# A decoder layer on one core: self-attention rebuilt with queries on the partitions

**Profile.** The page is one execution under the profiler, slowest core; times in us unless marked ns, Lnnn a source line. Parts: engine busy times, 40 slices in busy tenths (PEclk is TensorE's granted clock), DMA queues, the critical chain, the costliest instruction groups (busy, mean ns, idle before and its releaser), DMA issues. The chain is left out here.

```text
span 2092.8 us, 28125 instructions
## 1 busy us (share of the span) xinstructions
PE 1949.1 (93%) x9384; PEld 1580.5 (76%) x9384; DVE 1388.7 (66%) x2197; ACT 1117.1 (53%) x1561; POOL 685.5 (33%) x610
## 2 busy tenths in 40 slices
PE   6898988989898986999999999999999999999898
PEld 5787777777777875898777887777877789777576
DVE  5767676767766677046887468874578755788655
ACT  4444444444435343345777547776467764777721
POOL 3655656565656553130000410003200022010241
PEclk9999999999999998999999999999999999999999
DMA  3101000000101012330000210001100012200220
GB/s 132 51 10 40 19 31 25 25 25 25 40 10 40 11 71 76 152 95 18 8 16 16 67 31 8 16 16 57 41 4 16 16 49 66 101 16 8 70 88 31
DMA packets 54114, 85.74 MB, mean 41 GB/s; under 512 B 5748, under 2 KB 38900, under 8 KB 53110
## 3 DMA queue, kind: packets, MB, share of 16 engines
q1 hardware_dynamic: 54008, 84.37, 12.6%
HBM read 65.42 MB, written 18.93 MB: 40 GB/s over the span
## 5 line engine op out<-in xcount | busy, mean ns | idle before, releaser
L1090 PE MATMUL b_o_ps<-b_pr,b_v 128*97 128x512 f32 (+1 forms) x1440 | 376.8, 395 | 7.6 <-DVE b_pr L947 6.7
L1077 PE MATMUL b_s<-b_q,b_kt 97*128 97x512 f32 (+1 forms) x1440 | 375.0, 394 | 2.0 <-DVE b_v L1189 2.0
L947 DVE TENSOR_TENSOR b_pr<-b_pf,b_pr 128x1024 fp32r<-128x1024 f32 (+1 forms) x256 | 310.5, 1213 | 75.2 <-ACT b_pr L941 75.2
L1196 DVE TENSOR_REDUCE b_mx<-b_m 128x1 f32<-128x1024 f32 (+1 forms) x256 | 286.6, 1120 | 109.7 <-PE b_m L1050 108.4
L1090 PEld LDWEIGHTS b_o_ps<-b_pr,b_v 128*97 128x97 f32 (+1 forms) x1440 | 232.0, 163 | 109.6 <-ACT b_pr L941 7.5
L1147 ACT ACTIVATE b_pf<-b_s 128x1024 f32<-128x1024 f32 (+1 forms) x256 | 247.5, 967 | 124.0 <-PE b_s L1077 118.3
L1077 PEld LDWEIGHTS b_s<-b_q,b_kt 97*128 97x128 f32 (+1 forms) x1440 | 262.7, 185 | 64.8 <-DVE b_v L1189 2.7
L324 PE MATMUL a_ring<-a_xt,w_a 128*128 128x512 f32 x1152 | 286.4, 398 | 12.9 <-DVE a_xt L510 9.4
L941 ACT ACTIVATE b_pr<-b_pf 128x1024 fp32r<-128x1024 f32 (+1 forms) x256 | 257.7, 1007 | 47.0 <-PE b_o_ps L1090 43.3
L1239 POOL TENSOR_TENSOR b_y<-b_recs,b_o 96x512 f32<-96x512 f32 x32 | 41.9, 1309 | 691.3 <-ACT b_recs L1162 691.3
L324 PEld LDWEIGHTS a_ring<-a_xt,w_a 128*128 128x128 f32 x1152 | 214.2, 191 | 59.7 <-issue 12.1
(11 more groups left out here) (128 smaller groups left out, 2800.6 us busy)
## 6 DMA issues: line engine op xcount, KB each, us to landing
...
```

The costliest lines, as they stand in the source:

```text
L947: dve.tensor_tensor(pr[0:rows, k % 2, LO, 0:n], pf[0:rows, k % 2, 0:n], f(pr[0:rows, k % 2, HI, 0:n]), ALU.subtract).then_inc(p_lo.sem, 1)
L1077: mm = pe.matmul(ps_s[k % 2][0:rows, i * BANK:(i + 1) * BANK], kt[:, a, kv, t0:t0 + rows], q[:, kv % 2, m, hp * BANK:(hp + 1) * BANK], sta ...
L1090: mm = pe.matmul(ps_o[0:HD2 + 1, :], v[0:rows, a, t, g // 2, :], pr[0:rows, k % 2, m, i * BANK:(i + 1) * BANK], start=t == 0 and s == 0, s ...
L1196: dve.reduce_max(mx[:, g % 2, t, half:half + 1], ps_m[:, 0:MAXW[half][1]], X).then_inc(mx_made.sem, 1)
```

**Timings so far.**

| | us |
|---|---|
| device time, median of 3 runs (2098.42 to 2100.96) | 2099.32 |
| span of the profiled execution, first to last instruction | 2092.8 |
| self-attention ahead of the loop (to the first step of body 1) | 39.24 |
| seven bodies of the loop, from 39.24 to 723.29 | 684.05 |
| the eighth body, to the start of the last `add` at 807.18 | 83.89 |
| from there to the end of the span | 1285.6 |

**Task.**

```python
qkv = hidden_states @ w_qkv
q, k, v = jnp.split(qkv, [Q_SIZE, Q_SIZE + KV_SIZE], axis=-1)
...
q, k = _apply_rope(q, k, cos, sin)
qg = q.reshape(B, N_KV_HEADS, N_KV_GROUPS, T, HEAD_DIM)
att = jnp.einsum('bkgtd,bksd->bkgts', qg, k) * SCALING
att = jnp.where(causal, att, -jnp.inf)
att = jax.nn.softmax(att, axis=-1)
y = jnp.einsum('bkgts,bksd->bkgtd', att, v)
...
return y @ w_o
...
x = _layernorm(x + _L0_attn_ref(x, L0_attn_w_qkv, L0_attn_w_o), axis=-1)
x = _layernorm(x + _L0_xattn_ref(x, ctx_4096, ...), axis=-1)
x = _layernorm(x + _L0_ffn_ref(x, ...), axis=-1)
```

**Modification.** Self-attention's middle is rebuilt; projections, output products, rotary arithmetic and the other three stages compute the same as before.
- Scores are computed once, with the queries on the partitions, one head at a time (`s.h`, h from 0 to 15 over sequences and heads): three matmuls of 128 columns for the first 128 queries and three of 256 for the others, into one bank `ps_s`. `max`, `ones` and `shift` are gone.
- `tops` on DVE now scales the scores, adds the mask, writes the sum to SBUF (`masked_s`) and takes the extreme per query. `exp` on ACT takes two exponentials per head from SBUF, with the extreme as its bias and the row's sum as an accumulator. `rec` on DVE takes the reciprocal of two numbers per query row. `scale` on POOL multiplies the weights by it, two instructions per head. `mask` is gone.
- `tp.h` on PE transposes the weights, three transposes of 128 by 128 into one bank `ps_t`; ACT and DVE split them from PSUM (`hi_p`, `lo_p`).
- `pv.u` holds the six matmuls with V alone. Its bank `ps_y` is split straight from PSUM, by ACT (`hi_y`) and DVE (`lo_y`). `norm` and `low_y` are gone.
- `rope` on DVE is two steps, `cos` and `rsum`, that stand apart in the order. The ring has five banks and holds `proj` and `wo`.
- x is staged in a region of its own, shared with y, and the orders of all engines are written anew. Ahead of the loop there now stand also four `s` and two `tp`.

The core of the diff:

```diff
-        proj.1.4 max.1.0 proj.1.5 scores.0 vtr.1 proj.1.0 max.1.1 pv.0 proj.1.1 scores.1 max.1.2 proj.1.2
...
+        proj.1.4 tp.2 s.4 pv.0 proj.1.0 tp.3 s.5 proj.1.1 tp.4 s.6 pv.1 proj.1.5 tp.5 s.7 proj.1.2 vtr.1
...
-RINGED = ("proj", "max", "wo")
-RING = 3
-
-READS = {"vtr": "proj", "vt": "proj", "vhi": "proj", "vlo": "proj", "swap": "proj", "rope": "proj", "tops": "max",
-         "add": "wo"}
+RINGED = ("proj", "wo")
+RING = 5
+
+READS = {"vtr": "proj", "vt": "proj", "vhi": "proj", "vlo": "proj", "swap": "proj", "cos": "proj", "add": "wo"}
...
+        top, total, rec = (sb(f"a_{k}", [P, HEADS, 2]) for k in ("top", "total", "rec"))
+        masked_s = sb("a_ms", [P, 2, 3 * P])
+        p = sb("a_p", [P, 3, 3 * P])
+        pr = sb("a_pr", [P, 2, 2, 2, 3 * P], F32R)
+        y_mem = nc.sbuf_base
+        st.enter_context(nc.sbuf_tensor("a_y_mem", [P, 2 * 2 * GRP * T], F32))
+        y = nc.alloc_sbuf_tensor_at("a_y", [P, 2, 2, GRP, T], F32R, offset=y_mem)
+        staged = nc.alloc_sbuf_tensor_at("a_staged", [P, NHALF * C, HALF], F32, offset=y_mem)
 
         ring = [st.enter_context(nc.psum_tensor(f"a_ring{i}", [P, BANK], F32)) for i in range(RING)]
...
+        ps_s = st.enter_context(nc.psum_tensor("a_s", [P, BANK], F32))
+        ps_t = st.enter_context(nc.psum_tensor("a_t", [P, BANK], F32))
+        ps_y = st.enter_context(nc.psum_tensor("a_y_ps", [P, BANK], F32))
...
+            return staged[:, i, :], lambda part: xt[:, part, c, n * HALF:(n + 1) * HALF]
...
+                if 0 <= k < RING:
+                    s, value = left(ringed_first[k - RING][0], 0)
+                    pe.wait_ge(s.sem, value)
+                    before, ahead = ringed[k - RING]
+                    s, value = left(before, g0 - 1 + ahead)
+                    pe.wait_ge(s.sem, value)
+                elif k >= RING - FIRST:
+                    before, ahead = recent[-RING]
...
+                    if (n, t) == (0, TILE_K):
...
+            def scores(h, g):
+                b, n, q0 = h // GRP, h // (2 * GRP), h // GRP % 2 * T
+                pe.wait_ge(rope_lo.sem, rope_lo.at(g, n * NR + h % GRP + 2))
+                pe.wait_ge(mx_made.sem, mx_made.at(g, 2 * h))
                 for qt in range(2):
...
                     for i, (a, m) in enumerate(PARTS):
...
+                        mm = pe.matmul(ps_s[:, seen_by(qt)], qk[:, a, n, 1 + h % GRP, q0 + qt * P:q0 + (qt + 1) * P],
+                                       qk[:, m, n, 0, q0:q0 + (qt + 1) * P], start=i == 0, stop=i == 2)
                 mm.then_inc(s_made.sem, 1)
+
+            def turn_weights(h, g):
+                pe.wait_ge(scaled.sem, scaled.at(g, 2 * h + 2))
+                pe.wait_ge(p_lo.sem, p_lo.at(g, h))
+                for i in range(3):
+                    mm = pe.transpose(ps_t[:, i * P:(i + 1) * P], p[:, h % 3, i * P:(i + 1) * P], idf[:])
+                mm.then_inc(t_made.sem, 1)
 
             def values(u, g):
                 b = u // 2
                 pe.wait_ge(v_lo.sem, v_lo.at(g, b // 2 + 1))
...
+                pe.wait_ge(p_lo.sem, p_lo.at(g, 2 * u + 2))
+                pe.wait_ge(y_lo.sem, y_lo.at(g, u))
+                out = ps_y[:].rearrange("p (h q) -> p h q", h=2)
                 for kt in range(2):
                     for i, (a, m) in enumerate(PARTS):
...
+                        mm = pe.matmul(out[:, :, kt * P:T], v[:, b // 2, a, 2 * (b % 2) + kt, :],
+                                       pr[:, u % 2, m, :, kt * T:T + kt * P], start=kt == 0 and i == 0,
                                        stop=kt == 1 and i == 2, skip_group_check=True)
...
+                    act.wait_ge(pv_done.sem, pv_done.at(g, u + 1))
+                    act.activation(y[:, b % 2, HI, 2 * hp:2 * hp + 2, :].rearrange("p h q -> p (h q)"), ps_y[:],
                                    ACT.Copy).then_inc(y_hi.sem, 1)
...
+                    h = arg[0]
+                    act.wait_ge(mx_made.sem, mx_made.at(g, 2 * h + 2))
+                    act.wait_ge(t_made.sem, t_made.at(g, h - 2))
+                    for qt in range(2):
+                        s = act.activation(p[:, h % 3, seen_by(qt)], masked_s[:, h % 2, seen_by(qt)], ACT.Exp,
+                                           bias=top[:, h, qt:qt + 1], scale=-1.0, accum_out=total[:, h, qt:qt + 1])
+                    s.then_inc(exp_done.sem, 1)
+                elif kind == "hi_p":
+                    h = arg[0]
+                    act.wait_ge(t_made.sem, t_made.at(g, h + 1))
+                    act.wait_ge(pv_done.sem, pv_done.at(g, h // 2 - 1))
+                    act.activation(pr[:, h // 2 % 2, HI, h % 2, :], ps_t[:, 0:3 * P], ACT.Copy).then_inc(p_hi.sem, 1)
...
+                elif kind == "rsum":
+                    r = arg[0] * NR + ROPED.index(arg[1])
+                    dve.wait_ge(was_turned.sem, was_turned.at(g, r + 1))
+                    dve.wait_ge(was_cos.sem, was_cos.at(g, r + 1))
+                    dve.tensor_tensor(roped[:, r % 2, :], roped[:, r % 2, :], swapped[:, r % 2, :], ALU.add)\
+                       .then_inc(rope_sum.sem, 1)
...
+                    h = arg[0]
+                    dve.wait_ge(s_made.sem, s_made.at(g, h + 1))
+                    dve.wait_ge(exp_done.sem, exp_done.at(g, h - 1))
                     dve.sem_inc(held.sem, 1)
                     for qt in range(2):
...
+                        dve.tensor_tensor_reduce(masked_s[:, h % 2, seen_by(qt)], ps_s[:, seen_by(qt)],
+                                                 msk[:, qt, 0:(qt + 1) * P], -SCALE_A, -NEG, ALU.add, ALU.min,
+                                                 top[:, h, qt:qt + 1]).then_inc(mx_made.sem, 1)
+                elif kind == "rec":
+                    h = arg[0]
+                    dve.wait_ge(exp_done.sem, exp_done.at(g, h + 1))
+                    dve.reciprocal(rec[:, h, :], total[:, h, :]).then_inc(recips.sem, 1)
+                elif kind == "lo_p":
+                    h = arg[0]
+                    dve.wait_ge(p_hi.sem, p_hi.at(g, h + 1))
+                    dve.tensor_tensor(pr[:, h // 2 % 2, LO, h % 2, :], ps_t[:, 0:3 * P],
+                                      f(pr[:, h // 2 % 2, HI, h % 2, :]), ALU.subtract).then_inc(p_lo.sem, 1)
+                elif kind == "lo_y":
                     u = arg[0]
                     b, hp = u // 2, u % 2
...
+                    dve.wait_ge(y_hi.sem, y_hi.at(g, u + 1))
+                    dve.tensor_tensor(y[:, b % 2, LO, 2 * hp:2 * hp + 2, :].rearrange("p h q -> p (h q)"), ps_y[:],
+                                      f(y[:, b % 2, HI, 2 * hp:2 * hp + 2, :].rearrange("p h q -> p (h q)")),
+                                      ALU.subtract).then_inc(y_lo.sem, 1)
...
+                elif kind == "scale":
+                    h = arg[0]
+                    pool.wait_ge(recips.sem, recips.at(g, h + 1))
                     pool.sem_inc(held.sem, 1)
...
+                    for qt in range(2):
+                        seen = p[:, h % 3, seen_by(qt)]
+                        pool.tensor_scalar(seen, seen, rec[:, h, qt:qt + 1], None, ALU.mult).then_inc(scaled.sem, 1)
```

222 lines of the change are left out of this document (53 added, 169 removed).

**Estimate beforehand.** PE was taken as the bound: a body of 78.3 work + 2.0 + 1.7 waits = 82 us. 59 + 7 × 82 + 66 = 699 us against 807.2, so 108 less than 2099.3: 1991 us, range 1965 to 2062.

**Outcome.** Run time went down by 4.0%.

The changed kernel takes 2014.58 us (median, 2012.04 to 2015.41); the kernel before, timed beside it, 2100.14 (2098.42 to 2101.1). The ratio is 0.9598, with a 95% interval of 0.9583 to 0.9614: 85.6 us faster. The forecast was 1991, with a range of 1965 to 2062; the sign and the range hold, and 23.6 us of the forecast gain did not come.

A forecast was written before the change was run, and what follows sets the result against it.

The forecast's parts named there:

- PE sets the pace: Loop body: PE bounds it before and after; 97.7 us a body, 13.1 of them lost, becomes 82.
- PE's steps: PE's work in a body falls from 84.6 to 78.3 us, ends 77 and 81, scores 9.9 and transposes 4.3.
- The other engines: Loop body: POOL about 53 us with `scale` 0.85 a head, ACT about 52, DVE below 78.
- the third rival: POOL becomes the bound and the kernel is slower, if `scale` costs above 3.5 us a head; chance 0.09.
- The waits in the middle of the body: POOL's queue makes PE wait 0.5, 0.3, 0.8 us at `tp.8` to `tp.10`, `s.11` 0.4; 2.0 a body.
- The small waits: Of 4.7 us a body in small PE waits 1.7 stay, since DVE's splits no longer stand behind `rope`.
- The clock: The 1.7 us a body of low clock behind the 3.7 us output-product wait goes; near 0.5 only before the loop.
- Ahead of the loop: Loop starts at 59 us instead of 39.24 (52 to 62): `acc` wait delays `s.0`, then scores wait for projections' rope.
- The eighth body: Last body takes 66 us against 83.9: 62 for its lesser work plus 4 for lost cover.
- The rest: The span outside self-attention does the same work and stays at 1285.6 us.
- The waits come back: Rival: a head's six hops outlast their lead, PE loses 13.1 us a body, T (body time) 91.4, time 2066; chance 0.20.
- The transposes pipeline: PE transposes cost 0.09 us each; rival that they do not pipeline: body 87.3, time 2033, chance 0.06.

The follow-up runs named there:

- e_wide: Changed kernel with all six score matmuls of a head 256 columns wide instead of three of 128 and three of 256; ratio 0.9612 to the kernel before.
- c_tt: c_open with a head's two `scale` instructions on POOL made one two-input instruction of 384 columns; ratio 0.9413 to the kernel before.
- e_pool_order: Changed kernel with only orders moved in mid-body: on POOL `low_w` and `scale` interleaved, plus moves on ACT and DVE; ratio 0.9556 to the kernel before.
- e_scale_dve: Changed kernel with `scale` done on DVE right behind the reciprocal instead of on POOL; ratio 0.9586 to the kernel before.
- b_wo_free: Kernel before with `wo.0.0` later on PE, and `tops.2.2`, `add.0.0`, `tops.2.3` ahead of `norm.2` on DVE; ratio 0.9949 to the kernel before.
- e_acc: Changed kernel with DVE's wait for `acc` ahead of the loop moved from before the first `cos` to behind the last rope sum; ratio 0.9596 to the kernel before.
- e_start: Changed kernel with the five key and query projections gathered ahead of the first scores and the `acc` wait behind the rope sums; ratio 0.9533 to the kernel before.
- c_open: e_pool_order with a new order ahead of the loop, POOL's first steps there included; ratio 0.944 to the kernel before.
- b_wo_later: Kernel before with `wo.0.0` two `max` and one `scores` later on PE, its `add` accordingly later on DVE; ratio 1.0102 to the kernel before.
- e_rope_joined: Changed kernel with each `rsum` directly behind its `cos` in DVE's order of the body; ratio 0.9902 to the kernel before.
- e_ring4: Changed kernel with four ring banks for projections and output products instead of five; ratio 0.9609 to the kernel before.

**Why the prediction was right, and by how much it was off.**

The shortfall in the spans is 25.6 us: 2.2 ahead of the loop, 15.9 in seven bodies, 3.4 in the eighth, 4.1 in the stages behind. In time it is 23.6: the forecast added the 6.5 us by which the median lay above the profiled span of the kernel before, and here it lies 4.4 above. (A profiled run's own time is about 2 us above its span, in every run here; the rest is the difference between runs.)

**PE sets the pace: right.** It is busy 81.75 of 84.00 us. The body of the earlier trace rows and the one shown above differ by 13.0 us: PE's idle time falls from 8.3 to 2.25 us (6.0), the 1.7 us of low clock go, and PE's busy time at the full clock falls from 87.0 to 81.75 (5.3). So about six tenths of the gain are waits and clock that went, and four tenths are work; the forecast had 9.4 and 6.3, the same shares.

**PE's steps: one term was mis-sized, and its bound was wrong.** From start to start, less the waits, a body has 33.1 us of projections (33.0 was forecast), 22.6 of output products (22.0), 0.8 of `vtr` (0.7), 8.5 of `pv` (8.4), 4.3 of `tp` (4.3) and 12.4 of scores (9.9): 81.7 against 78.3, above the upper end of 81. The scores were taken from the row of the same shape, `vtr`, and bounded by 0.117; they cost 0.128, and 0.133 with a third more columns (e_wide). A row of the same shape but of another operand and type was not the nearest row; `max`, with `qk` as its weight, was, and even that was no upper end. The 84.6 us for the body before came out low in the same way: its steps, counted like this and at the full clock, take 87.2, since the prediction took each price from one of the cheapest rows (`max` alone has 4.8 us and not 3.7). The transposes were right. The Trainium skill's price ("TensorE: Matmul & The Clock Gate", Part 4), about 275 ns for one, is the length of a record here, to the digit (275 in the group above), while three of them start 0.082 us apart: as a cost to PE the trace does not agree with it.

**The other engines: `scale` was outside its bound.** It takes 1.5 us a head against 0.85, with 1.0 as the upper end, and POOL 62.8 us a body against 53. The bound came from `mask`, one input and no factor per partition, by columns; the rows now give 0.64 for 128 columns and 0.94 for 256, more than half of the smaller one not columns. The Trainium skill's 1.8 cycles an element ("GPSIMD Engine Reference", 3.1) would have made it 0.58, an estimate, and is further off; its 2.6 for two inputs gives 832 ns for 384 elements, an estimate, which is the mean in c_tt (POOL's subtraction of 512, in the earlier trace rows, takes 1.33 us, where the same figure would give 1.11, an estimate). ACT has 51.8 us, as forecast (52). POOL was still far from the 95.5 us at which the third rival decides, so that this error cost only waits.

**The waits in the middle of the body: right in place, cause and nearly in size.** 0.91, 0.46 and 0.89 us at `tp.8`, `tp.9` and `tp.10`, where 0.5, 0.3 and 0.8 were worked out from POOL's queue; e_pool_order removes them by that queue's order. That the sizes came so near is in part luck: PE reaches `tp.10` 2.2 us later in the body than was worked out, and `scale.10` ends 2.2 us later too. `s.11` does not wait 0.4 for its bank, because `tp.9` has waited ahead of it; in the eighth body, where `tp.9` waits for nothing, `s.11` waits 0.68. Behind POOL's queue stands a smaller limit, the 0.5 us for `lo_p` of e_pool_order. That e_scale_dve lost the whole 2.2 again is no limit of the chain: DVE has 13.5 us a body more to do there (60.9 against 47.4), and its `scale` stands still beside POOL.

**The small waits: 1.7 was forecast, some 0.3 came.** That made up for under half of the 3.4 us by which PE's steps were short, by luck, since the two have nothing in common. The 4.7 us of before that it was taken from were not all waits: the small waits on record are 2.0 a body, and 2.6 are the steps that take longer than their rows (87.2 against 84.6). The reason given, that splits no longer stand behind `rope` with its wait on POOL, holds for the new order: joined again, it costs 8.2 us a body. Whether it is also where the small waits of before came from is not shown: there DVE's joined `rope` waited 3.3 us a body for POOL, 0.7 at a time.

**The clock: right.** 1.00 in the bodies, 0.50 behind `s.0`. b_wo_free shows the 1.7 us of clock as a term of its own: with the same sum of waits in shorter pieces it came back.

**Ahead of the loop: right in the chain, 2.2 us short; one link was hardly a cause.** `s.0`, `s.1`, `s.2` and `tp.0` came at 30.53, 39.68, 48.25 and 53.81, where 29.5, 39, 47.5 and 52 were forecast. The four profiles with this order start the loop at 61.2 to 63.5, where 62 was the other end, and the one of the changed kernel is the shortest. The wait for `acc` is there (3.58 us on DVE, to 24.03), but without it the loop started at 61.86, at most 1.7 earlier (e_acc). The cause was the order of projections and scores, the second half of the forecast's chain (e_start, c_open).

**The eighth body: 3.4 us short.** 2 of them are the longer body itself; the 4 us for lost cover became 5.3. PE's timeline there has waits of 0.40 to 1.50 us at `s.11`, `tp.10`, `tp.12` to `tp.14` and `wo.3.0`, 5.5 in all, with the clock at 0.98.

**The rest.** 4.1 us more in stages whose code is the same. They are not the change's: from the last `add` to the end the fourteen profiles take 1285.6 to 1293.3 us with the same code, b_wo_later, with the old self-attention, 1291.5, and the kernel before is the shortest of all.

**The rivals.** "The waits come back" would have T = 91.4; e_rope_joined, one order away, is there (92.2). Its chance of 0.20 was not too high: what kept it off was the place of ten instructions on DVE, the rope sums. The transposes pipeline, and POOL is not the bound. That five banks mattered nobody had claimed; e_ring4 closes it.
